# Rebuilding the last stage of a fused two-layer decoder: expert sums as matmuls, more work on ScalarE, fused norm passes, new static order

### What does this kernel compute?

```python
# stage E: the tail of the cross-attention, then residual and norm
y = _ln(out @ w_out, g_o, b_o)           # (y - mean) / sqrt(var + 1e-5) * g_o + b_o
x = _layernorm(x + y)
# stage F: a mixture of 8 experts, chosen by an argmax over 128 logits
probs = softmax(x @ Wg + bg);  idx = argmax(probs);  p = probs[idx];  e_idx = idx % 8
h = relu(einsum('bsd,edf->besf', x, We) + be)
out = einsum('besf,bse->bsf', h, onehot(e_idx)) * p
x = _layernorm(x + out)
```

### What was edited?

In stage E the sum X + b_o is prepared ahead of the attention (`z.xb`), the gain is applied while ScalarE works out the power, and scale, bias and residual are one pass per tile. In stage F ScalarE takes the copies of XT and of the transposed choice; two passes are joined to one (F.one1); TensorE sums the selected experts onto the bias by products with the identity, tile by tile; ScalarE applies relu and probability as it reads PSUM; residual and statistics go tile by tile. The lists of turns of TensorE, VectorE and ScalarE are written anew. The diff, cut:

```diff
 TURNS = {
     "tensor":
...
-        "p6",
+        "p10 q1 p2 q1 p2 q5 p7",
...
+                    self.xb = XT[:, :].rearrange("p (i d) -> p i d", i=TT)
...
+                loaded(v, "e")
+                mark(v, "vector", v.tensor_tensor(z.xb, X[:, :, :], over(e_bo[:, :].unsqueeze(1), [P, TT, P]), ALU.add), "E.xb")
...
                 yield from moments(v, "E.o", res, 1e-5)
-                yield
-                yield from norm_vector_2(v, "E.o", res, res)
-                yield
-                v.wait_ge(*at("E.o.x1"))
-                for name, gain, op in (("go", e_go, ALU.mult), ("bo", e_bo, ALU.add)):
-                    mark(v, "vector", v.tensor_tensor(res[:, :, :], res[:, :, :], over(gain[:, :].unsqueeze(1), [P, TT, P]), op), f"E.{name}")
-                    yield
-                    v.wait_ge(*at(f"E.{name}"))
-                yield from norm_vector_1(v, "E", res[:, :, :], X)
+                for i in range(TT):
+                    mark(v, "vector", v.scalar_tensor_tensor(out=res[:, i, :], in0=res[:, i, :], scalar=lnt[:, 2 * i:2 * i + 1], in1=e_go[:, :], op0=ALU.subtract, op1=ALU.mult), f"E.go{i}")
+                yield
+                v.wait_ge(*at("E.o.power"))
+                yield from rsqrt_newton(v, "E.o", lnt[:, 8:10], lnt[:, 4:6], lnt[:, 10:12])
+                v.wait_ge(*at(f"E.go{TT - 1}"))
+                for i in range(TT):
+                    mark(v, "vector", v.scalar_tensor_tensor(out=res[:, i, :], in0=res[:, i, :], scalar=lnt[:, 8 + i:9 + i], in1=z.xb[:, i, :], op0=ALU.mult, op1=ALU.add), f"E.res{i}")
+                yield
+                v.wait_ge(*at(f"E.res{TT - 1}"))
+                yield from moments(v, "E", res, 1e-5)
...
-                pe.wait_ge(*at("F.hotT"))
-                for i in range(TT):
-                    m = pe.matmul(pf[:, 0, S + P * i:S + P * i + P], z.hotT[0:FE, i, :], f_be[:, :], start=True, stop=True)
-                m.then_inc(*done("tensor", "F.b_p"))
-                yield
                 experts(1)
+                for i, y in enumerate((pf[:, 0, S:S + P], ph[:, 0:P])):
+                    yield
+                    if i == 0:
+                        pe.wait_ge(*at("F.hotT"))
+                    else:
+                        pe.wait_ge(*at(f"F.sel{i}"))
+                    pe.matmul(y, z.hotT[0:FE, i, :], f_be[:, :], start=True, stop=False)
+                    for e in range(FE):
+                        m = pe.matmul(y, ident[:, :], z.h[:, i, e, :], start=False, stop=e == FE - 1)
+                    m.then_inc(*done("tensor", f"F.y_p{i}"))
...
-                copy_xT(v, "F", pf[:, 0, 0:S])
...
-                mark(v, "vector", v.tensor_scalar(z.one, z.l, 0.0, None, ALU.is_equal), "F.one0")
-                yield
-                v.wait_ge(*at("F.one0"))
-                mark(v, "vector", v.tensor_tensor(z.one, z.one, over(f_order[:, :].unsqueeze(1), [P, TT, P]), ALU.mult), "F.one1")
+                mark(v, "vector", v.scalar_tensor_tensor(out=z.one, in0=z.l, scalar=0.0, in1=over(f_order[:, :].unsqueeze(1), [P, TT, P]), op0=ALU.is_equal, op1=ALU.mult), "F.one1")
...
-                v.wait_ge(*at("F.exp1"))
-
-                mark(v, "vector", v.reciprocal(z.p, z.p), "F.p")
-                yield
-                v.wait_ge(*at("F.p"))
-                v.wait_ge(*at("F.hotT_p"))
-                mark(v, "vector", v.tensor_copy(z.hotT[0:FE, :, :].rearrange("p i q -> p (i q)"), pf[0:FE, 0, 0:S]), "F.hotT")
                 for i in range(TT):
                     yield
                     v.wait_ge(*at(f"F.h_p{i}"))
                     mark(v, "vector", v.tensor_tensor(z.h[:, i, :, :], pf[:, 1:3, :].rearrange("p b (e f) -> p (b e) f", f=P),
                                                       over(z.hot[:, i, :].unsqueeze(2), [P, FE, P]), ALU.mult), f"F.sel{i}")
-                    yield
-                    v.wait_ge(*at(f"F.sel{i}"))
-                    mark(v, "vector", v.tensor_reduce(z.y[:, i, :], z.h[:, i, :, :].rearrange("p e f -> p f e"), AX.X, ALU.add), f"F.y{i}")
-                yield
-                v.wait_ge(*at(f"F.y{TT - 1}"))
-                v.wait_ge(*at("F.b_p"))
-                mark(v, "vector", v.tensor_tensor(z.y, z.y, pf[:, 0, S:2 * S].rearrange("p (i f) -> p i f", i=TT), ALU.add), "F.yb")
-                yield
-                v.wait_ge(*at("F.yb"))
-                mark(v, "vector", v.scalar_tensor_tensor(out=z.y, in0=z.y, scalar=0.0, in1=over(z.p.unsqueeze(2), [P, TT, P]), op0=ALU.max, op1=ALU.mult), "F.yp")
-                yield
-                v.wait_ge(*at("F.yp"))
-                yield from norm_vector_1(v, "F", z.y, X)
+                    if i == 0:
+                        yield
+                        v.wait_ge(*at("F.exp1"))
+                        mark(v, "vector", v.reciprocal(z.p, z.p), "F.p")
+                for i in range(TT):
+                    yield
+                    v.wait_ge(*at(f"F.yp{i}"))
+                    mark(v, "vector", v.tensor_tensor(res[:, i, :], z.y[:, i, :], X[:, i, :], ALU.add), f"F.res{i}")
+                    yield
+                    v.wait_ge(*at(f"F.res{i}"))
+                    mark(v, "vector", v.bn_stats(lnt[:, 16 + 6 * i:22 + 6 * i], res[:, i, :]), f"F.st{i}")
+                yield
+                yield from moments_joined(v, "F", 1e-5)
...
+                a.wait_ge(*at("F.xT_p"))
+                mark(a, "scalar", a.activation(XT[:, :], pf[:, 0, 0:S], ACT.Copy), "F.xT")
+                yield
+                a.wait_ge(*at("F.one1"))
...
+                a.wait_ge(*at("F.hotT_p"))
+                mark(a, "scalar", a.activation(z.hotT[0:FE, :, :].rearrange("p i q -> p (i q)"), pf[0:FE, 0, 0:S], ACT.Copy), "F.hotT")
+                for i, y in enumerate((pf[:, 0, S:S + P], ph[:, 0:P])):
+                    yield
+                    if i == 0:
+                        a.wait_ge(*at("F.p"))
+                    a.wait_ge(*at(f"F.y_p{i}"))
+                    mark(a, "scalar", a.activation(z.y[:, i, :], y, ACT.Relu, scale=z.p[:, i:i + 1]), f"F.yp{i}")
```

### Where does the old version spend its time?

The page is one execution under the profiler, slowest core; times in us unless marked ns, Lnnn a source line. Parts: engine busy times, 40 slices in busy tenths (PEclk is TensorE's granted clock), DMA queues, the critical chain, the costliest instruction groups (busy, mean ns, idle before and its releaser), DMA issues.

```text
span 781.0 us, 12390 instructions; the slowest of 8 cores (776.8 to 781.0 us)
## 1 busy us (share of the span) xinstructions
PE 683.3 (87%) x4672; PEld 495.4 (63%) x4672; DVE 535.0 (69%) x1239; ACT 371.2 (48%) x937; POOL 101.3 (13%) x61
## 2 busy tenths in 40 slices
PE   1999897989859788999889969899999999999873
PEld 1677685978637677898756634464565666766631
DVE  2986967667769786667997799966445454553387
ACT  0355464676633555454752363425445465456500
POOL 2000303000094409650011000000000000000000
PEclk9999997999989998999998969999999999999986
DMA  6760000000000000000000000000000000000000
GB/s 144 176 143 3 1 1 0 1 1 2 1 0 1 1 1 0 2 1 2 1 1 1 2 0 1 1 1 0 2 1 1 1 1 2 1 2 1 1 1 14
DMA packets 20920, 10.06 MB, mean 13 GB/s; under 512 B 5806, under 2 KB 20604, under 8 KB 20860
## 3 DMA queue, kind: packets, MB, share of 16 engines
q1 hardware_dynamic: 20860, 9.26, 5.1%
HBM read 9.00 MB, written 0.26 MB: 12 GB/s over the span
## 4 chain that ended last, share of the span: by engine, by line
PE 41%; DVE 9%; ACT 4%; issue 3%; POOL 0%; DVEq 0%; ACTq 0%
PE ps L1993 8%; PE ps L2007 7%; PE ps L1978 6%; PE ps L1409 4%; PE ps L1941 3%; PE ps L1925 3%; PE ps L1694 3%; ACT area L2190 2%; DVE area L1795 2%; PE ps L1384 2%; DVE area L2102 1%; ACT area L1831 1%; PE ps L1361 1%; PE ps L1373 1%; DVE area L2307 1%
## 5 line engine op out<-in xcount | busy, mean ns | idle before, releaser
L2199 ACT ACTIVATE area<-ps 128x512 f32<-128x512 f32 (+1 forms) x128 | 70.6, 567 | 115.7 <-PE ps L1993 115.6
L2102 DVE CUSTOM_DVE_ANT_0 area<-ps,area 128x512 f32<-128x512 f32 (+1 forms) x128 | 82.0, 683 | 54.9 <-PE ps L1978 54.9
L1600 POOL TENSOR_TENSOR area<-area 128x2048 f32<-128x2048 f32 x16 | 72.0, 4517 | 136.3 <-DVE area L1493 113.5
L1993 PEld LDWEIGHTS ps<-ident,area 128*128 128x128 f32 (+1 forms) x480 | 52.9, 142 | 56.3 <-issue 30.5
L1993 PE MATMUL ps<-ident,area 128*128 128x128 f32 (+1 forms) x480 | 75.7, 285 | 8.4 <-ACT area L2190 6.2
L2007 PE MATMUL ps<-area 128*64 128x128 f32 (+1 forms) x960 | 75.2, 284 | 0.2 <-ACT area L2199 0.2
L1978 PE MATMUL ps<-area 64*128 64x512 f32 (+1 forms) x256 | 67.2, 612 | 5.8 <-DVE area L2102 4.4
L1409 PE MATMUL ps<-ident,area 128*128 128x128 f32 x512 | 64.4, 281 | 1.7 <-POOL area L1608 1.7
L1409 PEld LDWEIGHTS ps<-ident,area 128*128 128x128 f32 x512 | 61.1, 196 | 3.4 <-POOL area L1608 2.2
L2007 PEld LDWEIGHTS ps<-area 128*64 128x64 f32 (+1 forms) x960 | 50.8, 136 | 18.5 <-issue 17.3
L2190 ACT ACTIVATE area<-area 128x1857 f32<-128x1857 f32 x32 | 58.6, 1835 | 1.0 <-DVE area L2144 0.8
(11 more groups left out here) (353 smaller groups left out, 1274.3 us busy)
## 6 DMA issues: line engine op xcount, KB each, us to landing
area<-in_ctx SPq DMA_DIRECT2D x4, 768.0 KB
kvT<-in_L_ffn_Wq SPq DMA_DIRECT2D x1, 512.0 KB, 6.0
kvT<-in_L_ffn_Wk SPq DMA_DIRECT2D x1, 512.0 KB, 7.1
e_wkv<-in_L_xattn_w_kv SPq DMA_DIRECT2D x1, 512.0 KB, 5.3
f_we<-in_L_ffn_We SPq DMA_DIRECT2D x1, 512.0 KB
e_mask<-in_mask_BxS_bf SPq DMA_DIRECT2D x2, 200.1 KB, 6.8
X<-in_x SPq DMA_DIRECT2D x2, 128.0 KB, 3.2
kvT<-in_L_ffn_Wv SPq DMA_DIRECT2D x1, 256.0 KB, 6.9
```

Source lines behind the costliest of these rows:

```text
L1600: mark(g, "pool", g.tensor_tensor(z.e[n % 2].rearrange("p (h d e) -> p h d e", h=4, e=CE), over(z.mix[:, i, 4 * j:4 * j + 4, :].unsqueeze( ...
L1993: m = pe.transpose(ph[0:erows(t), P * (2 * (t % 2) + r):P * (2 * (t % 2) + r) + P], SE.s[n % 2][:, r, P * t:P * t + erows(t)], ident[:, :])
L2102: mark(v, "vector", v.tensor_tensor_reduce(out=z.s[n % 2][:, r, lo:hi], in0=pf[:, r, 0:hi - lo], in1=z.neg[:, lo:hi], scale=1.0, scalar=z. ...
L2199: mark(a, "scalar", a.activation(z.pT[g % E_RING][0:q, 0:len(t), :, :].rearrange("p t r q -> p (t r q)"), ph[0:q, 0:2 * P * len(t)], ACT.C ...
```

### How fast was the old version?

| what | before |
|---|---|
| median of 3 runs | 783.09 us (782.37 to 783.12) |
| the profiled execution, its own time | 783.04 us |
| its span (slowest core; all: 776.8 to 781.0) | 781.0 us |
| TensorE busy | 683.3 us, 87% |
| VectorE busy | 535.0 us, 69% |
| ScalarE busy | 371.2 us, 48% |
| chain that ended last | PE 41%, DVE 9%, ACT 4%, issue 3% |

### Faster or slower?

Slower: a run takes 1.7% more time than it did.

The kernel after takes 796.1 us (median of 4, 793.87 to 800.56) beside 782.73 us before (median of 4): ratio 1.0172, 95% interval 1.0133 to 1.0210. It is slower by some 13 us, where 5 us less was forecast.

A forecast was written before the change was run, and what follows sets the result against it. The prediction took the end to be bound by a chain of short steps of two sequences sharing VectorE and TensorE queues, not by TensorE's throughput. Terms -1.5, -3.8, -0.7 and +0.9 sum to -5.1 us, giving 778.0 us, range 775.0 to 781.0.

The forecast's parts named there:

- The rest of the plan is nearly the same: Everything ahead of the changed end: the prediction gave it no term in its sum of -5.1 us.
- the gain at the end: The last 40 us, stages E and F of the last sequence: four terms that sum to -5.1 us.
- The start of the last sequence's stage F: Its first transposes start near 755.6 instead of 757.08, queued behind all sums of the other sequence: -1.5 us.
- Transposes to first selection: Stage F, last sequence: 5.4 us instead of 9.2, with comparison, reciprocal, copy and a wait off the path: -3.8 us.
- The second expert products: Stage F, last sequence: 3.44 us at low clock against 1.98 at full; half the difference taken: -0.7 us.
- From the end of those products to the moments: Stage F, last sequence: 5.9 us instead of 5.06, matmul sums being no shorter than the VectorE sum: +0.9 us.
- the way to slower: Stage F: clock stays low, sums take about 4 us per tile, about 786 us in all; chance of slower 0.05.
- the terms of the end: Stage F start -1.5, transposes to first selection -3.8, second expert products -0.7, from their end to the moments +0.9 us.

### Why was the prediction wrong?

**The main cause.** The kernel after is 13 us slower since its lists of turns were written anew for the whole program, and the new order costs time in stages A and B, whose code is unchanged: on the slowest core +8.0 us in stage A and +5.1 us in stage B. With the new order of stages A to D alone and the old end, the median core went from 778.8 to 786.0 us (16 cores against 60). With only the end new and the old order ahead of it, the one execution that can be compared took 778.5 us, where before took 783.6.

The step of the prediction that failed is its sentence "The rest of the plan is nearly the same": everything ahead of the end was held to be worth nothing, and it is worth +13.1 us on the slowest core. The new lists differ from their first line on, and what they cost can't be read from rows of before, which was a reason for a wider range and a lower chance of faster. A second step failed beside it: the gain at the end, forecast at 5 us in all, did not come on five of the eight cores, the slowest among them (36.1 us before, 37.2 after), because TensorE's clock fell there. Together the two make up nearly all of the distance between 5 us less and 13 us more.

**Stage A.** In the new order TensorE's granted clock falls to half from about 35.2 us on while the engine is recorded as busy without a gap (granted 0.50 in 40 to 55 us on the slowest core, 1.00 before). How long it stays low differs by core, 0 to 27.4 us, and a time is that of the slowest of eight cores: the slowest core lay 9.4 us above the median core in the profiled execution of after (6.9 to 12.5 in its four executions), 3.3 us before. The new order of the start alone, on the old kernel, does it again (up to 20.9 us of low clock, stage A to 104.3 us, 790.5 us against 783.6 in one execution each). Over all profiled cores the clock between 20 and 60 us is 1.00 on 40 of 40 with the old order of the start and below 1.00 on 21 of 24 with the new one, and more than 11 us of low clock in stage A came up on none of the 40 and on 9 of the 24. What in the new order brings the clock down is not shown.

**Stage B.** The new order makes it 153.5 to 156.7 us on all cores of after instead of 149.5 to 152.0, and with the new order of stages B to D alone the median core lost 5.0 us. The clock is at most a part of it: on core 3 stage B grew by 4.0 us (153.6 against 149.6), while its low clock grew from 18.0 to 21.5 us, half of which, 1.8 us, can be lost. TensorE's waits on that core are (engine and line waited for, us, times, longest), before:

```profile
...
PE ps L1025 <- ACT area L1276: 3.1, 1, 3.1
PE ps L1001 <- ACT area L1257: 2.4, 3, 1.1
...
PE ps L1001 <- DVE area L1212: 1.6, 2, 1.2
...
PE ps L1031 <- DVE X L578: 0.9, 1, 0.9
```

and after, where everything stands 5 lines lower:

```profile
...
PE ps L1006 <- DVE area L1217: 2.4, 3, 1.7
PE ps L1006 <- ACT area L1262: 2.3, 3, 1.0
...
PE ps L1030 <- DVE res L563: 1.8, 1, 1.8
PE ps L1015 <- DVE area L1200: 1.7, 5, 0.7
PE ps L1030 <- ACT area L1281: 1.6, 1, 1.6
PE ps L1036 <- DVE X L583: 1.5, 1, 1.5
PE ps L993 <- DVE area L1175: 1.4, 1, 1.4
```

TensorE is busy for 126.3 of 149.6 us there before and for 128.0 of 153.6 after: 2.3 us more of idle time and 1.7 us more of work time. The work time is about what the clock can account for. The idle time lies in several waits for VectorE that grew or are new, while the waits for ScalarE shrank (the longest from 3.1 to 1.6 us). Which of the three lists causes it wasn't tried.

**The start of the last sequence's stage F** (forecast: 11.7 us after the start of its output product, against 13.94 before, as all sums of the other sequence are queued ahead). Measured 12.6 us with only the end new and the full clock: TensorE waits 1.95 us for the other sequence's first selection, which was put at its own length of 1.2, as it stands in VectorE's queue behind passes of the last sequence's norm. It is 15.7 us on the slowest core of after, where the other sequence's second expert products took 3.10 us and its first sum 3.78.

**Transposes to first selection** (forecast 5.4 against 9.2 before). Measured 6.0 on both (the forecast's own terms add up to 5.5). This was the largest gain and it came, 0.6 us short: the copies on ScalarE and the joined pass took the reciprocal, one comparison and the waits behind the other sequence off the path.

**The second expert products** (forecast: half of the way from 3.44 to 1.98). They took 1.98 on the cores of after that kept the clock, 2.93 to 3.10 on the other five (3.09 on the slowest), and 1.98 or 3.46 on cores with only the end new.

**From the end of those products to the moments** (forecast 5.9 against 5.06 before, that is +0.9, since matmul sums are no shorter than the VectorE sum). Measured 5.9 with the full clock and 7.9 on the slowest core of after, whose first sum took 3.71 us instead of 2.00. The mechanism was right; that the clock would fall there was named as the way to slower, and it did on five of eight cores, for 6.4 us more (37.2 against 30.8). It was priced at 786 us in all, with a chance of 0.05 for slower; it took the end from 36.4 us to 37.2, so it cancelled the gain and made no loss of note. Why it comes up on five of eight cores with the new order ahead of the end, and on none of sixteen with the old one, stays open.

In sum, at the full clock the terms of the end give -4.1 us where -5.1 was forecast. Each was within a microsecond: the output product started 1.1 us later instead of 0.8, the start of stage F came 0.9 us and the first selection 0.6 us later than forecast behind it, and the second expert products took 0.7 us less. The two executions that can be compared, one with only the end new and one of before, differ by the forecast 5.1 us, and that this fits to a tenth is luck: the median core gained 4.1 us in one session and 2.8 in the other. The terms were worked out for a kernel that changed only there.

### What carries over to other kernels?

A list that fixes the order of the whole program is part of the change, as much as the code: when a planner writes it anew, keep the old order up to the stage that changed, or time the new order with the old code first. On eight cores judge by the spread over cores as well as by the median core, as the slowest sets the time and a clock that falls on some of them only is paid in full. Work moved to TensorE is worth what its clock is at that place; where it waits between short pieces, products that nobody reads cost nothing here and held the end at 30.8 to 30.9 us on all eight cores, where without them three to four of eight had it and the others took 32.3 to 32.7. They were tried with the old order ahead of the end; whether they would also mend an end of 37.2 us wasn't.

### What did the runs show of the hardware?

TensorE's granted clock fell to 0.50 in the middle of a stretch that its records show as busy for 5.00 of 5.00 us, in an order whose work just before was in part small: products of 9 and 18 columns, 96 x 96 transposes and products over 32 rows. The old order has the same pieces, arranged otherwise, and kept 1.00 on all 40 profiled cores from 20 to 60 us, the new one on 3 of 24. That the smallness matters is argued and not shown; that the order does is shown. The Trainium skill, page "TensorE: Matmul & The Clock Gate", section "What's actually happening", gives two levels, 1.2 and 2.4 GHz, chosen by how busy the engine has been, with the low one for an idle engine. The trace agrees on the levels (0.50 and 1.00), but here, on the slowest core, the engine fell to the low one with no idle time on record. The ends of matmuls are modelled in these records, so short gaps may be hidden, but on this core no two matmuls started more than 0.33 us apart in the 10 us before the clock fell.

One program, one execution, and the low clock of stage A was 0 to 27.4 us by core. The same section of the Trainium skill says that one kernel can have a different number of matmuls at the low clock from run to run. The trace shows the like between the cores of one execution, with 11 us between the ends of stage A on the luckiest and unluckiest core (94.0 and 105.4).

In the end, a core of the kernel after took the low clock either in the first sums of both sequences (3.78 us each, on five cores) or in neither (2.05 us each, on three), though TensorE's waits ahead of them were equal to 0.02 us (1.94 to 1.95 and 0.87 to 0.88). One of the three had it earlier instead, in the other sequence's second expert products (3.62 us against 1.98).
